# Mamba stage: ScalarE asks by name for the table set that holds both exponential and logarithm

**Profiler page.** One profiled execution on the slowest core, in us unless ns is written; L12 is line 12 of the kernel. 1 busy time (PEld: TensorE's weight loads), 2 busy tenths in 40 slices (PEclk: granted clock), 3 DMA queues, 4 the chain that ended last, 5 costly groups with the idle time before them and its releaser, 6 DMA issues. The chain is left out here.

```text
span 2359.2 us, 38446 instructions
## 1 busy us (share of the span) xinstructions
PE 1815.0 (77%) x12059; PEld 1050.5 (45%) x12059; DVE 1695.6 (72%) x2326; ACT 1285.4 (54%) x2498; POOL 1138.8 (48%) x1395
## 2 busy tenths in 40 slices
PE   3888888875326999246888888888888888676995
PEld 2566666664203666222333333333333332544774
DVE  3477777776625999659899988999999994542443
ACT  3688888883202333213666666666666666311442
POOL 2488888884174777224343333334333331355442
PEclk8789999987567999666999999999999999687997
DMA  5222232224211111345555454545554440211225
GB/s 208 85 96 96 93 96 94 95 97 146 67 52 34 43 43 44 88 163 157 156 154 156 129 156 154 156 130 159 157 166 140 135 136 22 74 37 51 58 59 135
DMA packets 259246, 254.64 MB, mean 108 GB/s; under 512 B 25177, under 2 KB 218394, under 8 KB 258794
## 3 DMA queue, kind: packets, MB, share of 16 engines
q1 hardware_dynamic: 250442, 234.42, 32.2%
q0 software_dynamic: 8608, 17.78, 2.3%
HBM read 148.55 MB, written 103.58 MB: 107 GB/s over the span
## 5 line engine op out<-in xcount | busy, mean ns | idle before, releaser
L2190 ACT ACTIVATE at_prob<-at_T 128x512 f32<-128x512 f32 x1024 | 555.6, 595 | 295.4 <-PE at_T L2104 226.8
L2253 DVE TENSOR_REDUCE at_part<-at_S 128x2 f32<-128x1024 f32 x512 | 615.1, 1221 | 23.2 <-PE at_S L2081 12.2
L390 POOL TENSOR_TENSOR all_XN<-mb_h,mb_Crep 128x1024 f32<-128x1024 f32 x128 | 301.5, 2368 | 70.6 <-DVE mb_h L587 68.3
L2176 PE MATMUL at_AC<-at_prob,a_Vg 128*32 128x512 f32 x2048 | 276.6, 612 | 0.2
L1994 POOL TENSOR_TENSOR a_slab<-a_slab,at_qe 128x288 f32<-128x288 f32 (+1 forms) x128 | 85.7, 669 | 253.6 <-DMA a_slab<-skew 245.4
L1987 POOL COPY at_qe<-at_qe 128x508 f32<-128x508 f32 x128 | 77.7, 608 | 252.1 <-ACT at_qe L2210 251.6
L2252 DVE TENSOR_TENSOR at_S<-at_S,a_slab 128x400 f32<-128x400 f32 (+4 forms) x320 | 152.7, 477 | 49.9 <-PE at_S L2081 30.8
L2104 PE MATMUL at_T<-all_ident,a_slab 128*128 128x128 f32 x1024 | 184.9, 293 | 0.0
L2081 PE MATMUL at_S<-a_KL,a_Q 64*128 64x512 bf16 (+3 forms) x768 | 131.4, 339 | 69.0 <-DVE at_part L2253 35.4
L483 ACT ACTIVATE mb_ub<-mb_uT,mb_BT 128x256 f32<-128x256 f32 x352 | 149.2, 495 | 38.6 <-DVE mb_uT L551 38.6
L712 PE MATMUL mb_Y<-all_ident,all_XN 128*128 128x128 f32 x1024 | 145.4, 295 | 27.3 <-POOL all_XN L390 27.3
(11 more groups left out here) (286 smaller groups left out, 3913.0 us busy)
## 6 DMA issues: line engine op xcount, KB each, us to landing
skew<-at_qe SPq DMA_DIRECT2D x128, 400.0 KB, 3.0
a_slab<-skew SPq DMA_DIRECT2D x96, 400.0 KB, 3.4
mb_Crep<-mamba_bc SPq DMA_DIRECT2D x128, 256.0 KB, 3.1
mb_Brep<-mamba_bc SPq DMA_DIRECT2D x40, 256.0 KB, 3.5
ffn_rows<-all_zero SPq DMA_DIRECT2D x18, 520.0 KB, 5.7
e_xs<-ffn_rows SPq DMA_DIRECT2D x141, 65.0 KB, 1.7
a_Q<-qk_parts SPq DMA_DIRECT2D x64, 96.0 KB
a_KL<-qk_parts SPq DMA_DIRECT2D x64, 96.0 KB
```

Source lines behind the costliest of these rows:

```text
L390: pool.tensor_tensor(hc[:, t % NK, :, :], h[:, t % NH, :, :], Crep[:, t % NC:t % NC + 1, :].broadcast_to([P, C, W]), ALU.mult).then_inc(s[ ...
L2176: last = pe.matmul(AC[STRIP * h:STRIP * (h + 1), :], Vg[:, x // 2 % 2, kt, h, :], prob[:, (32 * x + 4 * p + h) % NPROB, :], start=(p == 0) ...
L2190: nc.scalar.activation(prob[:, g % NPROB, :], T[:, m % 3, :], ACT.Exp).then_inc(s["t_done"], 1)
L2253: dve.tensor_reduce(part[:, q % 2, half, h:h + 2], S[:, n % 2, :, :], AX, ALU.max, negate=True).then_inc(s["s_done"], 1)
```

**Starting point.**

- time, median of 3 runs: 2356.41 us (2355.07 to 2356.99)
- the profiled execution: 2360.95 us, span 2359.2 us
- busy over the span: TensorE, VectorE: 77%, 72%
- busy over the span: ScalarE, GpSimd: 54%, 48%
- mean granted TensorE clock: 0.887
- GpSimd, states times C (line 390): 128 of 2368 ns, 301.5 us busy
- GpSimd, drive (line 381): 40 of 2539 ns, 101.5 us busy
- ScalarE, decays (line 500): 176 of 710 ns and 80 of 678 ns

**Computes.**

```python
xz = x @ W_in
x_e, z = jnp.split(xz, 2, axis=-1)
...
xc = silu(xc)                                  # depthwise convolution of x_e, 4 taps
x_dbl = xc @ W_x                               # delta_r, Bmat, Cmat
delta = jax.nn.softplus(delta_r @ W_dt + b_dt)
A = -jnp.exp(A_log)
deltaA = jnp.exp(delta[..., None] * A[None, None])
deltaB_x = delta[..., None] * Bmat[:, :, None, :] * xc[..., None]
_, H = lax.associative_scan(combine, (deltaA, deltaB_x), axis=1)
y = jnp.einsum('bldn,bln->bld', H, Cmat) + xc * D[None, None, :]
y = y * silu(z)
return y @ W_out
```

**Modification.** Two lines are added on ScalarE: a load of the named set before the first exponential, and the same load behind every unit's Silu. The compute instructions and the waits stay as they are.

```diff
             @block.scalar
             def _(act):
+                logs_and_exps = "natural_log_exp_and_others"
+                nc.scalar.preload_act_table_set(logs_and_exps)
                 act.wait_ge(weights.loaded, 16 * weights.loads)
                 nc.scalar.activation(Aneg[:, :, :], Aneg[:, :, :], ACT.Exp).then_inc(s["r_ok"], 1)
...
                     nc.scalar.activation(act_in[:, v % 2, :, :], pre[:, :, :], ACT.Silu).then_inc(s["silu_ok"], 1)
+                    nc.scalar.preload_act_table_set(logs_and_exps)
```

**After the run.** The kernel now needs 1.1% less time.

The changed kernel took 2330.27 us (median of 4, 2329.59 to 2332.65) where the kernel before took 2356.41 us: ratio 0.9886, 95% interval 0.9869 to 0.9903, 26.1 us less. In a later pair the two gave 2332.42 us against 2355.52 us: 23.1 us less by these medians, 21.0 us by the ratio over the runs, 0.9911 (0.9892 to 0.9930). There single runs of the changed kernel lay between 2324.3 and 2340.6 us, and those of the kernel before between 2347.8 and 2359.6 us.

The account below looks back on a forecast made before the run. GpSimd was taken to pace the Mamba stage, waiting on VectorE's scan and ScalarE's loads. Gains of 20.5 + 1.3 = 21.8 us, less 2 us, gave 2356.4 - 19.8 = about 2336.6 us, range 2332 to 2347 us.

Parts of the forecast that it names:

- Which loads go, and that no automatic one stays: ScalarE, Mamba stage: 8 loads at the logarithm and 8 of 15 at line 500 go, 16 x 1.283 = 20.5 us.
- The opposite case: ScalarE, Mamba stage: automatic loads all stay beside nine named ones, adding 10.3 us, 2366.7 us; chance of slower 0.03.
- That the loads are exposed: Mamba units: GpSimd waits for VectorE's scan, the scan for ScalarE's decays; 2.57 us less on ScalarE starts GpSimd 2.57 us sooner.
- The price of a load, 1.283 us from its row: ScalarE's table loads in the Mamba stage: each removed load saves its profile time of 1.283 us.
- The deduction of 2 us: Mamba units where another wait, a transposition on TensorE, ends soon after: 2 us taken off the expected gain.
- 21.8 us of loads for a ceiling: Mamba stage: largest expected gain, 20.5 us from 16 loads plus 1.3 us from the first unit's load moved into idle time.

**Why the prediction was right in kind and too small in size.**

The main cause of the gain is the removal of 16 table loads on ScalarE, 8 ahead of the logarithm and 8 ahead of the first decays that follow softplus, each of which lay whole on the path from ScalarE through VectorE's scan to GpSimd. With all 16 put back, the kernel took 2351.7 us against 2354.0 us for the kernel before, run beside it (ratio 0.9986, interval 0.9968 to 1.0004), and a unit of the Mamba stage 59.0 to 59.2 us again, where the changed kernel needs 56.3 to 56.6 us. GpSimd's wait for the scan was 68.3 us before, 44.4 us after the change, and 67.0 us with the loads put back.

- **Which loads go, and that no automatic one stays: right.** The changed kernel has 17 loads in the stage, and 33 stood there before (32 in the units and one at the start). The opposite case, in which the named loads would have come on top of the automatic ones, did not happen.
- **That the loads are exposed: right.** The prediction argued that GpSimd waits for the scan and the scan for ScalarE, so that a load less on ScalarE lets all three start sooner. One load per unit put back ahead of the logarithm makes a unit 1.22 to 1.27 us longer, one ahead of the decays 1.34 to 1.42 us, both 2.65 to 2.70 us. The prices add up. Eight loads put into ScalarE's idle time instead did not cost their 10 us: the median was 2.5 us above that of the changed kernel run beside it, inside the scatter, and a unit with such a load can take 56.32 us, as without it.
- **The price of a load, 1.283 us from its row: a little too low at one of the two places.** Between two operations that would overlap, the load costs 1.4 us from start to start; between Exp and Ln, which wait for one another, 1.29 us. The Trainium skill (ScalarE: Activation LUTs, What ACT_TABLE_LOAD costs) gives 1283 ns for the load, and 93 ns of overlap of neighbouring operations; the traces agree with both. It adds a drain of about 1380 ns to every switch to a different set; the traces do not show it, since in the kernel before, with its automatic load between them, Exp to Ln took 2.37 us from start to start (118.09 to 120.46 us), 1.29 us more than the 1.08 us without a load.
- **The deduction of 2 us, for units in which another wait (a transposition on TensorE) ends soon after: the step that failed.** The prediction took 21.8 us of loads for a ceiling (16 of 1.283 us and 1.3 us at the start) and subtracted 2 us. No such unit was found: in the profiled pair no unit became less than 2.37 us shorter, and with one load put back the whole of it came back. By the runs' own prices the sum is 8 x 1.27 + 8 x 1.40 + 1.3 (the first unit's load, moved into idle time) = 22.7 us, where the prediction had 19.8 us: 2.0 us of the difference are the deduction, 0.9 us the price.
- **The scatter between executions was left out of the range.** The sum of 22.7 us would give 2333.7 us, inside the stated range of 2332 to 2347 us. The first pair measured 2330.27 us, 26.1 us less than before and 3.4 us beyond that sum; the later pair gave 23.1 us by the medians and 21.0 us by the ratio, and its 2332.42 us lie just inside. So on which side of the lower bound a pair falls is in part chance. In the later pair single runs of the unchanged code spread over 16 us, with spans from 2322.6 us at a mean granted TensorE clock of 0.900 to 2338.1 us at 0.888. The lower bound left no room for that. Not all of the 3.4 us is traced. In the profiled pair, 30.5 us apart, 23.5 us lie ahead of the point behind which no removed load stood. Some of what they have over 22.7 us is visible as slower matmuls in the kernel before: the last product of the softplus input took 1056 ns in one unit for 587 to 692 ns in most others, and ScalarE waited 2.34 us for it against 1.60 us in the same unit after; the transposes of u took 421 ns in another unit for 272 ns in the same unit after. The other 7.0 us, 5.2 of them behind the Mamba stage, belong to no load: with all 16 put back the part behind the stage took 1786.4 us, as in the changed kernel (1786.8 us), and 1792.0 us in the kernel before, whose profiled execution ran 4.5 us above its median.

Left open: whether fewer waits also keep TensorE's clock up. The granted clock in two units in mid-stage was 0.93 with both loads, 0.94 with either, 0.95 with neither, but the kernel with loads in idle time had units at 0.88 and at 0.95 in one trace, and its six whole units took 342.4 and 343.9 us in two traces for 337.5 and 337.8 us in those of the changed kernel. To fill TensorE's waits with work, so as to hold the clock apart from the loads, wasn't tried.

**What to carry to other kernels.**

Where one engine alternates between functions, look in the trace for its table loads and ask which set would serve the longest run of them: here the automatic loads alternated between Exp and Ln although one set holds both, and naming it behind the last function that needs another set took away half of the loads. Price each load by the wait that it stands in, from start to start of its neighbours and not by its row alone: on this path, with another engine waiting, the whole of it counted, and in idle time it did not cost its row, though that it costs nothing was not shown. Take off an allowance for other waits only where the trace shows such a wait. Ranges should carry the scatter between runs as well as the doubt about the change.

**What the runs showed of the hardware that was not expected.**

A load of the set that is already active costs the same 1.283 us as the automatic loads of the kernel before; it is not skipped. The same code in the same run takes 57.80 us for one unit and 56.32 us for another, at granted clocks of 0.88 and 0.95, so about 1.5 us of a unit go with TensorE's clock although TensorE is busy for only 50 to 53 us of it.
